# Layer norm of the three merges in two fused VectorE operations, with statistics, addition and the transposes of x one step earlier

### What is the reference?

```python
out = jnp.einsum('bhij,bjd->bhid', attn, v)
out = out.transpose(0, 2, 1, 3).reshape(b, n, HEADS * DIM_HEAD)      # 1024 wide
y = out @ Wout                                                        # 256 wide
mean = y.mean(axis=-1, keepdims=True)
var = ((y - mean) ** 2).mean(axis=-1, keepdims=True)
x = x + (y - mean) * jax.lax.rsqrt(var + eps) * g_out
```

### Which lines change?

The norm was three VectorE operations over 256 columns, y = (y_ps - mean) * rstd, yg = y * g, X = X + yg. It becomes two, yg = (y_ps - mean) * g (`center`, which doesn't need the root) and X = yg * rstd + X. The buffer `y` goes. On all engines the steps behind the products move: variance, root and norm of tile t come in step t, where they came in step t + 1, and `turn_x`, `high_of_x`, `low_of_x`, `pick_own`, `place_own` and the statistics of x also come one or two steps earlier. On VectorE `take` of the next tile now stands ahead of the variance; on ScalarE the root of tile t now stands ahead of `take` of tile t + 2. TensorE waits for `centered` before it uses a half of y_ps again, where it waited for the second link of the chain. The zeros of `keep_warm` are 8 matmuls ahead of the last tile alone (10, or 4 in L2, ahead of each of the last two before).

```diff
             def pick_own(t):
...
-                if t >= tiles - 2:
-                    keep_warm(pe, keep["zeros16"], t_ps[:, 0, 0:ONE_BANK], 4)
+                if t == tiles - 1:
+                    keep_warm(pe, keep["zeros16"], t_ps[:, 0, 0:ONE_BANK], 8)
...
             def turn_x(t):
-                if t >= tiles - 2:
-                    keep_warm(pe, keep["zeros16"], t_ps[:, 0, 0:ONE_BANK], 10)
+                if t == tiles - 1:
+                    keep_warm(pe, keep["zeros16"], t_ps[:, 0, 0:ONE_BANK], 8)
...
                 wait(pe, lo_ready, t + 1)
-                wait(pe, chain, t * LINKS - 2 * LINKS + 2)
+                wait(pe, centered, t - 1)
...
-            pipelined(pe, tiles, [(turn, 1), (products, 0)] + ([(turn_x, -2)] if experts_follow is not None else [])
-                      + ([(pick_own, -2)] if own_follows else []))
+            pipelined(pe, tiles, [(turn, 1), (products, 0)] + ([(turn_x, -1)] if experts_follow is not None else [])
+                      + ([(pick_own, -1)] if own_follows else []))
...
-                pipelined(a, tiles, [(take, 1), (root, -1), (high_of_weights, 0), (high_of_x, -2)])
+                pipelined(a, tiles, [(take, 1), (root, 0), (high_of_weights, 0), (high_of_x, -1)])
...
-                pipelined(a, tiles, [(take, 1), (root, -1), (place_own, -2)])
+                pipelined(a, tiles, [(take, 1), (root, 0), (place_own, -1)])
             else:
-                pipelined(a, tiles, [(take, 1), (root, -1)])
+                pipelined(a, tiles, [(take, 1), (root, 0)])
...
+            def center(t):
+
+                off = t % 2
+                wait(v, var_ready, t + 1)
+                v.scalar_tensor_tensor(out=yg[:, :], in0=y_ps[:, off, 0:D], scalar=mv[:, off, 0:1], in1=gr[:, :],
+                                       op0=ALU.subtract, op1=ALU.mult).then_inc(centered, 1)
+
             def norm(t):
 
                 off = t % 2
                 wait(v, std_ready, t + 1)
-                v.reciprocal(rstd[:, :], std[:, off:off + 1]).then_inc(chain, 1)
-                wait(v, chain, t * LINKS + 1)
-                v.tensor_scalar(y[:, :], y_ps[:, off, 0:D], mv[:, off, 0:1], rstd[:, :], ALU.subtract, ALU.mult).then_inc(chain, 1)
-                wait(v, chain, t * LINKS + 2)
-                v.tensor_tensor(yg[:, :], y[:, :], gr[:, :], ALU.mult).then_inc(chain, 1)
-                wait(v, chain, t * LINKS + 3)
+                v.reciprocal(rstd[:, :], std[:, off:off + 1]).then_inc(rstd_ready, 1)
+                wait(v, rstd_ready, t + 1)
+                wait(v, centered, t + 1)
                 Xt = X[:, first + t, :]
-                v.tensor_tensor(Xt, Xt, yg[:, :], ALU.add).then_inc(added, 1)
+                v.scalar_tensor_tensor(out=Xt, in0=yg[:, :], scalar=rstd[:, :], in1=Xt, op0=ALU.mult,
+                                       op1=ALU.add).then_inc(added, 1)
...
-                pipelined(v, tiles, [(variance, -1), (take, 1), (norm, -1), (low_of_x, -3)])
+                pipelined(v, tiles, [(take, 1), (variance, 0), (center, 0), (norm, 0), (low_of_x, -1)])
...
-                pipelined(v, tiles, [(variance, -1), (take, 1), (x_statistics, -2), (norm, -1), (own_statistics, -3)])
+                pipelined(v, tiles, [(take, 1), (variance, 0), (center, 0), (norm, 0), (x_statistics, -1), (own_statistics, -1)])
             else:
-                pipelined(v, tiles, [(variance, -1), (take, 1), (x_statistics, -2), (norm, -1)])
+                pipelined(v, tiles, [(take, 1), (variance, 0), (center, 0), (norm, 0), (x_statistics, -1)])
```

More of the change, by code:

```diff
@@ L1819, in merge @@
     rstd = sb("rstd", [P, 1])
-    y = sb("y", [P, D])
     yg = sb("yg", [P, D])
@@ L1823, in merge @@
     y_ps = ps("y_ps", [P, 2, ONE_BANK])
-    turned, hi_ready, lo_ready, product, stats, var_ready, std_ready, chain, added, eps_ready = (
+    turned, hi_ready, lo_ready, product, stats, var_ready, std_ready, rstd_ready, centered, added, eps_ready = (
         sem(n) for n in ("turned", "hi_ready", "lo_ready", "product", "stats", "var_ready",
-                         "std_ready", "chain", "added", "eps_ready"))
-    LINKS = 3
+                         "std_ready", "rstd_ready", "centered", "added", "eps_ready"))
     if experts_follow is not None:
```

### What did one profiled run look like?

The page is one execution under the profiler, slowest core; times in us unless marked ns, Lnnn a source line. Parts: engine busy times, 40 slices in busy tenths (PEclk is TensorE's granted clock), DMA queues, the critical chain, the costliest instruction groups (busy, mean ns, idle before and its releaser), DMA issues. The chain is left out here.

```text
span 873.9 us, 21678 instructions; the slowest of 8 cores (851.6 to 873.9 us)
## 1 busy us (share of the span) xinstructions
PE 779.5 (89%) x7887; PEld 592.5 (68%) x7887; DVE 691.4 (79%) x1546; ACT 553.4 (63%) x1216; POOL 373.9 (43%) x698
## 2 busy tenths in 40 slices
PE   5878988999999989889988979999999797769996
PEld 2425545778888878578875558788888695536775
DVE  7846887899999969466694469999999696656884
ACT  2336667999999944121104269999999532547882
POOL 2900003668787724450000036688887281012540
PEclk9879999999999999899999989999999999777887
DMA  5011004988666300200005959999997201053420
GB/s 135 0 27 31 0 1 98 158 171 201 128 132 119 51 1 1 60 1 1 1 0 163 216 153 279 234 281 234 281 235 198 68 4 49 1 113 98 130 77 14
DMA packets 106475, 90.52 MB, mean 104 GB/s; under 512 B 69444, under 2 KB 88160, under 8 KB 106368
## 3 DMA queue, kind: packets, MB, share of 16 engines
q1 hardware_dynamic: 105328, 88.08, 42.5%
q10 hardware_dynamic: 1040, 1.05, 0.4%
HBM read 67.51 MB, written 0.43 MB: 78 GB/s over the span
## 5 line engine op out<-in xcount | busy, mean ns | idle before, releaser
L1640 DVE CUSTOM_DVE_ANT_0 L2a_prob<-L2a_s_ps,L_bias,NS 128x896 f32<-128x896 f32 (+6 forms) x112 | 88.4, 820 | 1.4 <-POOL L_bias L1755 0.7
L1566 PE MATMUL L2a_t_ps<-ident,L2a_prob 128*128 128x128 f32 x512 | 85.8, 280 | 2.3 <-ACT L2a_prob L1681 2.2
L1681 ACT ACTIVATE L2a_prob<-L2a_prob,L2a_ext 128x896 f32<-128x896 f32 (+6 forms) x112 | 86.3, 773 | 0.0
L1649 DVE SCALAR_TENSOR_TENSOR L2a_pT_lo<-L2a_t_ps,L2a_pT_hi 128x512 f16<-128x512 f32 x128 | 82.8, 678 | 2.5 <-ACT L2a_pT_hi L1689 2.4
L1681 ACT ACTIVATE L0a_prob<-L0a_prob,L0a_ext 128x128 f32<-128x128 f32 (+6 forms) x112 | 80.1, 726 | 0.0
L1640 DVE CUSTOM_DVE_ANT_0 L0a_prob<-L0a_s_ps,L_bias,NS 128x128 f32<-128x128 f32 (+6 forms) x112 | 78.9, 739 | 1.1 <-PE L0a_s_ps L1554 0.7
L1566 PE MATMUL L0a_t_ps<-ident,L0a_prob 128*128 128x128 f32 x448 | 75.4, 280 | 0.8 <-ACT L0a_prob L1681 0.8
L1649 DVE SCALAR_TENSOR_TENSOR L0a_pT_lo<-L0a_t_ps,L0a_pT_hi 128x512 f16<-128x512 f32 x112 | 71.6, 684 | 4.0 <-ACT L0a_pT_hi L1689 4.0
L1689 ACT ACTIVATE L2a_pT_hi<-L2a_t_ps 128x512 f16<-128x512 f32 x128 | 70.6, 588 | 2.3 <-PE L2a_t_ps L1566 0.7
L1552 PE MATMUL L2a_s_ps<-K,O 128*128 128x512 f16 (+1 forms) x192 | 61.0, 331 | 5.8 <-PEq L106 5.0
L1552 PE MATMUL L0a_s_ps<-K,O 128*128 128x512 f16 (+2 forms) x192 | 58.4, 326 | 5.3 <-DVE L0a_ext L1640 4.3
(11 more groups left out here) (527 smaller groups left out, 2734.6 us busy)
## 6 DMA issues: line engine op xcount, KB each, us to landing
L_bias<-table SPq DMA_DIRECT2D x32, 512.0 KB, 5.0
L_bias<-in_fside_16xSxS SPq DMA_DIRECT2D x16, 512.0 KB, 7.8
L_bias<-in_fside_16xSxS SPq DMA_DIRECT2D x16, 448.0 KB, 5.1
L_bias<-in_fside_16xSxS SPq DMA_DIRECT2D x16, 384.0 KB, 5.7
L_bias<-in_fside_16xSxS SPq DMA_DIRECT2D x16, 320.0 KB, 6.3
L_bias<-in_fside_16xSxS SPq DMA_DIRECT2D x16, 256.0 KB, 3.5
L_first_q<-O SPq DMA_DIRECT2D x28, 128.0 KB, 3.5
Wq<-in_L_cond_Wq SPq DMA_DIRECT2D x3, 1024.0 KB, 5.0
```

The costliest lines, as they stand in the source:

```text
L1566: last = pe.transpose(t_ps[bank][:, j * P:(j + 1) * P], prob[u % 2][:, i * P:(i + 1) * P], ident[:, :])
L1640: v.tensor_tensor_reduce(out=out, in0=score_tile(p), in1=src, scale=unscale, scalar=NS[:, u, r:r + 1], op0=ALU.add, op1=ALU.min, accum_out ...
L1649: v.scalar_tensor_tensor(out=pT_lo[slot][:, :], in0=t_ps[bank][:, :], scalar=P_SCALE, in1=pT_hi[slot][:, :], op0=ALU.mult, op1=ALU.subtrac ...
L1681: a.activation(rows, rows, ACT.Exp, bias=top, scale=-1.0, accum_out=rsum[u % 3][:, r:r + 1]).then_inc(exp_done, 1)
```

### How long did it take before?

| | us |
|---|---|
| time, median of 3 runs | 880.8 (867.38 to 880.94) |
| the profiled execution, its own time | 875.67 |
| its span, slowest core | 873.9 |
| spans of the 8 cores | 851.6 to 873.9 |

### What was predicted before the run?

In the two long merges TensorE and VectorE were both nearly full, neither alone the bound. Savings of 3 + 3 + 1 + 0.8 + clock 1 - 1 = 8 us took 880.8 to about 872.5 us, range 858 to 879.

### Faster or slower?

The edit saved 1.4% of the run time.

The changed kernel took 856.4 us in the middle of its undisturbed runs (855.98 to 856.79), the kernel before 867.38 and 869.82: the ratio is 0.9863 (95% interval 0.9838 to 0.9888), 1.4% faster, about 12 us.

A forecast was written before the change was run, and what follows sets the result against it.

The forecast's parts named there:

- L2m, TensorE's stops: In L2m, one operation between SBUF operands instead of two ends TensorE's stops: about 3 us saved, plus some clock, 1 us.
- The drain of L0m: Behind L0m's last products, the drain falls from 7.4 to 4.3 us, 3 us saved; the last weight blocks await the last root.
- The loop in L0m: In L0m, ScalarE's take of tile t + 2 behind tile t's root makes about 4.3 us a tile against 4.0: 1 us lost.
- L2m's drain and L3m: A shorter chain of norm operations, about 2.6 us becoming 1.8, saves 1 us in L2m's drain and 0.8 us in L3m.
- The way to the other side: Both long merges: loop costs 0.5 us for each of 14 tiles, lower clock another 5 us; the time ends near 888 us.

### Why was the prediction right, and where it missed?

The forecast was 1% less, about 8 us; measured was 1.4%, about 12 us. The main cause of the outcome is the fused norm: with it alone, and every step where it was, the kernel took 0.9866 of the time before (0.9817 to 0.9916), against 0.9863 for the whole change; with the new order alone it took 1.0046 (1.0016 to 1.0077).

Of the 8.1 us that the fused norm alone took off the three merges, 3.6 are in L2m ahead of its last products. 3.3 of these are shown to be VectorE operations with both operands in SBUF that stood still behind GpSimd's instructions: with these instructions moved behind the products, and the old norm, the stage was 3.3 us shorter. Another 1.6 us (L2m's drain 0.7, L3m 0.9) came where GpSimd had no work; there the gain is the shorter norm and the product with g that no longer waits for the root. The 2.9 us in L0m are of both kinds, in parts that no run separates.

- **L2m, TensorE's stops: right in cause, a little too large.** The forecast had TensorE standing for an operation held beside GpSimd, and the lower clock behind it, 3 and 1 us. Up to the last products L2m went from 37.4 to 34.1 us (medians of the cores), 3.3 us. With GpSimd's scaling held back and nothing else changed it took 34.1 too. So the whole 3.3 us were GpSimd's, the part at the lower clock included (on four of the 8 cores the granted clock fell to its lower level, 0.50, for 3.4 us behind a stop of 2.05 us; with GpSimd held back the last tile took 3.1 us on every core). That TensorE no longer stops at all was not so: on one core the changed kernel still has a stop of 0.57 us, behind an addition of 2.32 us. The Trainium skill, "SBUF — State Buffer", section "Who interferes with whom", says that a VectorE instruction with two SBUF inputs contends with a GpSimd instruction that reads SBUF, and that the pair of ports which the two share is an exclusive lock. The trace agrees where GpSimd runs a tensor_tensor: its 2.39 us from 704.59 on held an operation of 0.42 us from 704.92 to 707.27.
- **The drain of L0m: right in sum (3 us forecast, 3.2 measured: 8.6 to 5.4), and right in what ends it.** The forecast said that the last weight blocks would wait for the last root and GpSimd's subtraction, beginning 1.6 us behind the products, would end the drain. It began 1.6 us behind them (341.92 to 343.56 on core 2) and ended last; with the weights put ahead of the root the drain was 4.4 us, 1.0 less. The forecast didn't say which half of the change pays: the fused norm alone gave 1.5 us of it (7.1). The other 1.7 came with the order and with fewer matmuls of zeros (8 in place of 20), which the forecast didn't count: with the fused norm alone, TensorE went through 20 zeros and two turns behind the last products without idle time.
- **The loop in L0m: the term that missed.** The new loop is ScalarE's take of a tile, which now stands behind the root of an earlier one. The forecast put the period of a tile at 4.3 us against 4.0, by adding the durations of the operations on the loop, and counted 1 us as lost. Measured was a period of 3.93 us, TensorE's own, and L0m came 0.7 us sooner to its last products, not later. Two things were wrong. The rows of one engine overlap by about 0.1 us (behind a root of 0.29 us the next row starts 0.20 us after the root's start), so the sum of durations is too long: from root to root the loop took 3.85 to 3.94 us on core 2 where a tile has one block of weights (4.37 where it has two). And the forecast put nothing on the other side, though the fused norm shortens VectorE's step in this stage too: alone it brought the last products 1.4 us forward. The order gave 0.7 of that back, 0.5 by the loop (it went when the weights were moved ahead of the root) and 0.2 by one more turn of x ahead of the last products (0.21 us a tile on TensorE).
- **L2m's drain and L3m: right.** 1 and 0.8 us forecast, 1.1 and 0.9 measured. In L3m the three operations became two and one of them runs beside the root; the fused norm alone gives L3m's 0.9 us and 0.7 us of L2m's drain.
- **The way to the other side: the mechanism is real, its carrier was another.** The forecast's slower case was the loop binding every tile. With the order alone, without the fused norm, a tile of L0m did become 5.0 us on VectorE: ScalarE's weights stand right behind the root, GpSimd's subtraction begins 0.2 us before the product with g, and that product took 1360 ns in place of 814. L0m took 40.1 us to its last products, not 34.0. The fused norm is what kept the new order from that: its product with g reads PSUM (484 ns, never held), and its addition begins 0.3 us before the subtraction.
- **The sum.** The terms of the forecast were 8 us, the merges gave 9.2; the difference is L0m ahead of its last products (0.7 us won where 1 lost was forecast), less 0.6 us that L2m fell short. The whole kernel gained 9.7 to 14 us by the interval of the ratio. What the 0.5 to 5 us beyond the merges are isn't shown; the stages between the merges vary by several us from core to core in both kernels. On the 880.8 us that the forecast started from, the ratio makes 868.7 us, 4 us below the forecast of 872.5 and within its range of 858 to 879. The measured 856.4 us itself is below that range, because the kernel it is compared with took 867 to 870 us and not 880.8: the starting time of the forecast was off by more than its whole gain. The forecast also gave the two long merges as 37 and 33 us, where by the cut used here they are 42.6 and 43.1; no term of its sum rests on that.

### What carries over to other kernels?

Where VectorE and GpSimd work side by side, look for VectorE operations whose tensor operands are both in SBUF and whose duration varies from tile to tile: fusing them so that one operand comes from PSUM gave 8 us here. Undisturbed, the norm of a tile fell by only 0.4 us (0.54 + 0.42 + 0.42 against 0.48 + 0.48), and where VectorE wasn't the last to be waited for, this was worth little: in L2m ahead of its last products the end of the holds was worth 3.3 us and the shorter norm 0.3. Before steps are moved, look where the other engine's instructions start within the tile: the same new order, with its fewer zeros, was worth 1 us in the merges with one norm and cost 4 us with the other, mostly because in one case an instruction of 1.3 us began 0.3 us behind the start of a VectorE operation between SBUF operands and in the other 0.2 us ahead of it. And look at what fills a drain: where matmuls of zeros stand between the last products and the end, an earlier norm gains nothing beyond them. And a loop is measured from start to start; the sum of durations overstated this one by 0.4 us in 4.

### What did the runs show of the hardware that was not expected?

The hold depends on GpSimd's operation. Of 393 VectorE operations of the norms in L0m and L2m with both tensor operands in SBUF that began during a tensor_tensor of GpSimd (rows of over 0.6 us, all six traces, all cores), 370 were held, and each of these ended 0.28 to 0.29 us behind the end of GpSimd's; the other 23 began in its last 0.2 us. Beside its tensor_scalar of the same size the hold was shorter: with the fused norm alone, core 2,

```profile
701.66 2.85 POOL L183 TENSOR_SCALAR Wq<-Wq,gcol 128x1024 f32<-128x1024 f32 x1
...
703.70 0.49 DVE L1983 SCALAR_TENSOR_TENSOR X<-L2m_yg,L2m_rstd,X 128x256 f32<-128x256 f32 x1
...
711.48 2.85 POOL L183 TENSOR_SCALAR Wq<-Wq,gcol 128x1024 f32<-128x1024 f32 x1
...
711.99 0.89 DVE L1983 SCALAR_TENSOR_TENSOR X<-L2m_yg,L2m_rstd,X 128x256 f32<-128x256 f32 x1
```

the addition took its 0.49 us in the middle of GpSimd's 2.85 us once, and 0.89 us the other time, in neither case until GpSimd was done: 711.99 + 0.89 is 712.88, 1.4 us into GpSimd's instruction and 1.45 before its end at 714.33. The other traces show the same. Of 81 such operations beside this tensor_scalar (2.84 to 3.11 us), 31 were held, and each of them ended 1.45 to 1.46 us before GpSimd's did; of the 50 that took their own time, 48 began 0.9 us or more behind its start. So this tensor_scalar held VectorE in its first half alone. The Trainium skill, "SBUF — State Buffer", section "Who interferes with whom", calls the shared pair of ports an exclusive lock; held for the whole of the instruction it would have kept the two additions until 704.51 and 714.33, and they ended at 704.19 and 712.88. Here the measurement decides. No run says why the second half is free.
